# Attention with causal mask on eight cores: narrow key blocks put together in one score bank, mask products ahead of the score products

**Profiler page.** One profiled execution on the slowest core, in us unless ns is written; L12 is line 12 of the kernel. 1 busy time (PEld: TensorE's weight loads), 2 busy tenths in 40 slices (PEclk: granted clock), 3 DMA queues, 4 the chain that ended last, 5 costly groups with the idle time before them and its releaser, 6 DMA issues. The chain is left out here.

```text
span 502.3 us, 7962 instructions; the slowest of 8 cores (494.7 to 502.3 us)
## 1 busy us (share of the span) xinstructions
PE 461.5 (92%) x3066; PEld 335.5 (67%) x3066; DVE 281.5 (56%) x572; ACT 196.7 (39%) x449; POOL 199.5 (40%) x179
## 2 busy tenths in 40 slices
PE   6669799999988999989998999989999969999996
PEld 6538477687667878644573565457677857888884
DVE  2568195395493069696667656535601657743443
ACT  2212614324214563044443445555654353422310
POOL 1450842703515332035304823650821367547400
PEclk9958998998999999999998997999999999999999
DMA  7943066084087299680348434501200623313002
GB/s 188 329 144 103 1 143 213 1 173 184 1 138 175 80 241 210 191 187 22 65 107 169 104 65 91 121 1 32 76 4 1 192 65 125 104 45 84 0 1 84
DMA packets 35145, 53.51 MB, mean 107 GB/s; under 512 B 3088, under 2 KB 12432, under 8 KB 35104
## 3 DMA queue, kind: packets, MB, share of 16 engines
q1 hardware_dynamic: 35040, 52.91, 41.1%
q0 software_dynamic: 32, 0.07, 0.1%
q10 hardware_dynamic: 34, 0.02, 0.0%
HBM read 40.27 MB, written 12.58 MB: 105 GB/s over the span
## 5 line engine op out<-in xcount | busy, mean ns | idle before, releaser
L1282 ACT ACTIVATE probs<-ps_s 128x256 f32<-128x256 f32 (+15 forms) x288 | 83.9, 379 | 100.7 <-PE ps_s L1420 97.2
L1411 PEld LDWEIGHTS ps_s<-q_stack,k_stack 98*128 98x128 f32 x288 | 48.8, 191 | 23.6 <-ACT probs L1282 17.8
L1411 PE MATMUL ps_s<-q_stack,k_stack 98*128 98x256 f32 (+15 forms) x288 | 64.3, 315 | 0.3 <-ACT probs L1282 0.3
L1316 DVE TENSOR_REDUCE mpart<-ps_m 128x1 f32<-128x512 f32 x72 | 47.9, 689 | 25.4 <-PE ps_m L109 25.2
L109 PE MATMUL ps_m<-k_stack,q_stack 96*128 96x512 f32 x120 | 54.4, 459 | 5.6 <-DVE mpart L1316 3.2
L1652 POOL TENSOR_TENSOR w_lo<-w_stage,w_hi 128x512 fp32r<-128x512 f32 x28 | 42.4, 1535 | 30.8 <-ACT w_hi L1677 30.8
L1255 POOL TENSOR_TENSOR pair<-probs 128x480 f32<-128x480 f32 (+3 forms) x48 | 47.2, 1013 | 4.5 <-ACT probs L1282 4.5
L1319 DVE CUSTOM_DVE_ANT_0 junk_b<-ps_m,mask_keys 128x512 bf16<-128x512 f32 x48 | 32.4, 690 | 26.3 <-PE ps_m L109 25.4
L1435 PE MATMUL ps_o<-probs,v_all 128*32 128x256 f32 (+15 forms) x576 | 46.0, 392 | 0.2 <-ACT o_sb L1271 0.2
L109 PEld LDWEIGHTS ps_m<-k_stack,q_stack 96*128 96x128 f32 x120 | 22.9, 193 | 28.1 <-DVE mpart L1316 16.1
L1251 POOL COPY pair<-probs 128x128 f32<-128x128 f32 x12 | 3.5, 291 | 76.8 <-ACT probs L1282 52.5
(11 more groups left out here) (243 smaller groups left out, 1029.1 us busy)
## 6 DMA issues: line engine op xcount, KB each, us to landing
k_stack<-k_scratch SPq DMA_DIRECT2D x48, 256.0 KB, 6.3
k_scratch<-qk_out SPq DMA_DIRECT2D x16, 512.0 KB, 9.2
w_stage<-in_w SPq DMA_DIRECT2D x28, 256.0 KB, 3.0
xtf<-in_xt SPq DMA_DIRECT2D x4, 1024.0 KB, 8.1
xn<-in_x SPq DMA_DIRECT2D x4, 1024.0 KB, 12.3
q_stack<-q_scratch SPq DMA_DIRECT2D x12, 256.0 KB, 7.1
q_scratch<-qk_out SPq DMA_DIRECT2D x4, 512.0 KB, 11.8
nrm<-in_wk SPq DMA_DIRECT2D x1, 1024.0 KB, 15.3
```

Of the source, the lines that this page charges most:

```text
L1282: nc.scalar.activation(probs[n % PROBS][:, h, off:end], ps_s[(HG * n + h) % SCORE_BANKS][:, off:end], ACT.Exp, scale=SCALE).then_inc(exp_d ...
L1316: nc.vector.tensor_reduce(out, ps[:, :], AX.X, ALU.max).then_inc(unit_free, 1)
L1411: mm = pe.matmul(ps[:, off:end], ks[g % 2][0:MROWS, k // CT, h, k % CT * P:(k % CT + 1) * P], qs[g % 3][0:MROWS, h, off:end], start=True, ...
```

**Starting point.**

| what | value |
|---|---|
| time, median of 3 | 508.42 us (508.02 to 510.19) |
| the profiled execution, its time as the span of the slowest core (4) | 502.3 us |
| PE busy over the span | 461.5 us (92%) |
| DVE busy | 281.5 us (56%) |
| ACT busy | 196.7 us (39%) |
| exponentials, L1282 | 288, 83.9 us busy |
| granted TensorE clock, mean of core 4 | 0.961 |

**Reference program.**

```python
x = _L0_cond_ref(x, ...)                      # adapter with an expert chosen by domain, layer norm
h = layernorm(x, gamma1, beta1)
Q, K, V = ...                                 # 16 heads of 32
scores = einsum('bhqd,bhkd->bhqk', Q, K) / sqrt(32)
scores = where(tril, scores, -inf)
attn = softmax(scores, axis=-1)
ctx = einsum('bhqk,bhkd->bhqd', attn, V)
x1 = x + ctx @ Wo + bo
x2 = x1 + gelu(layernorm(x1, gamma2, beta2) @ W1 + b1) @ W2 + b2
return x + g * (x2 - x)
```

**Change tried.** The key blocks of one block of the attention are dealt into "packs": in the blocks of 512 columns, key blocks 0 to 7 stay alone and 8 to 15 become three packs, (8, 9, 15), (10, 11, 12) and (13, 14); group 3's blocks become (0, 1), (2, 3), (4, 5), (6, 7), (8, 9, 15), (10, 11, 12), (13, 14) and (0, 1, 7), (2, 3, 4), (5, 6). The rounds go from 72 to 43. Each round has one exponential a head, 172 where there were 288; the products keep their number and their shapes. The mask's products now come first in the round, behind a wait for all four exponentials of the round before, and the score products add to them. The units are dealt over 43 rounds in place of 72, and sorted by chunk of keys; `keep_pace` works by rounds, and its products go from 16 to 5.

```diff
     def units_of(b):
-        return max_units(b, *blocks[b]) + [("t", b)]
+        return sorted(max_units(b, *blocks[b]), key=lambda u: u[5]) + [("t", b)]
...
-    steps = [(b, k) for b in range(NB) for k in range(blocks[b][2] // OWN_ROWS)]
...
+    def packs_of(b):
+
+        left = list(range(blocks[b][2] // OWN_ROWS))
+        packs = [[k] for k in left if pairs_in(b, k)]
+        left = left[len(packs):]
+        while left:
+            pack, room = [], OWN
+            for k in list(left):
+                if width(b, k) <= room:
+                    pack.append(k)
+                    left.remove(k)
+                    room -= width(b, k)
+            packs.append(pack)
+        return packs
+
+    steps = [(b, pack) for b in range(NB) for pack in packs_of(b)]
...
-        work = [blocks[b][2] - offset(n) + 100 for n in own[:-lead]]
+        work = [total(n) + 100 for n in own[:-lead]]
...
-                for c in range(QT):
-                    if c == QT // 2 and b + 1 < NB:
+                for i, c in enumerate(sorted(range(QT), key=lambda c: released(b, c) if reload else c)):
+                    if i == QT // 2 and b + 1 < NB:
                         stack_max(b + 1)
                     if reload:
 
-                        sp.wait_ge(pv_done, first_step[b] + (c + 1) * CT)
+                        sp.wait_ge(pv_done, released(b, c))
...
-                    nc.scalar.activation(probs[n % PROBS][:, h, off:end], ps_s[(HG * n + h) % SCORE_BANKS][:, off:end],
+                    nc.scalar.activation(probs[n % PROBS][:, h, 0:total(n)], ps_s[(HG * n + h) % SCORE_BANKS][:, 0:total(n)],
                                          ACT.Exp, scale=SCALE).then_inc(exp_done, 1)
...
-                mm = pe.matmul(ps[:, off:end], ks[g % 2][0:MROWS, k // CT, h, k % CT * P:(k % CT + 1) * P],
-                               qs[g % 3][0:MROWS, h, off:end], start=True, stop=not diagonal(n))
-                if not diagonal(n):
-                    mm.then_inc(s_done, 1)
+                for k, off, at in pieces(n):
+                    mm = pe.matmul(ps[:, at:at + end - off], ks[g % 2][0:MROWS, k // CT, h, k % CT * P:(k % CT + 1) * P],
+                                   qs[g % 3][0:MROWS, h, off:end], start=(at == 0 and not diagonals(n)), stop=True,
+                                   skip_group_check=True)
+                mm.then_inc(s_done, 1)
 
             def hide(n):
 
-                off = offset(n)
                 for h in range(HG):
-                    pe.matmul(ps_s[h][:, off:off + OWN_ROWS], ident_h[:, :], causal[:, :], start=False, stop=True)\
-                      .then_inc(s_done, 1)
+                    if n:
+                        pe.wait_ge(exp_done, HG * (n - 1) + h + 1)
+                    for at in diagonals(n):
+                        pe.matmul(ps_s[h][:, at:at + OWN_ROWS], ident_h[:, :], causal[:, :],
+                                  start=(at == diagonals(n)[0]), stop=False, skip_group_check=True)
...
-                narrow = b == NB - 2 and blocks[b][2] - offset(n) <= P
+                narrow = b == NB - 2 and total(n) <= 2 * P
...
                 todo = share[n]
+                hide(n)
                 for h in range(HG):
                     scores(n, h)
                     if h % 2 and h // 2 < len(todo):
                         unit(todo[h // 2])
-                if diagonal(n):
-                    hide(n)
```

More of the change, by code:

```diff
@@ L1039, in units_of @@
     def units_of(b):
-        return max_units(b, *blocks[b]) + [("t", b)]
+        return sorted(max_units(b, *blocks[b]), key=lambda u: u[5]) + [("t", b)]
     units = [u for b in range(1, NB) for u in units_of(b)]
     number = {u: i for i, u in enumerate(units)}
-    steps = [(b, k) for b in range(NB) for k in range(blocks[b][2] // OWN_ROWS)]
-    first_step = [steps.index((b, 0)) for b in range(NB)]
-    last_step = [first_step[b] + blocks[b][2] // OWN_ROWS - 1 for b in range(NB)]
-    def offset(n):
-        b, k = steps[n]
-        return max(blocks[b][1], k * OWN_ROWS)
@@ L1054, in diagonal, with first_column, width, pairs_in @@
[L1054 to L1065, removed]
+    def first_column(b, k):
+        return max(blocks[b][1], k * OWN_ROWS)
+    def width(b, k):
+        return blocks[b][2] - first_column(b, k)
+    def pairs_in(b, k):
+        return blocks[b][2] - blocks[b][1] == OWN and k < BLOCKS // 2
@@ new lines, in attend, with place, pieces, total @@
+    first_step = [min(n for n, (a, _) in enumerate(steps) if a == b) for b in range(NB)]
+    last_step = [max(n for n, (a, _) in enumerate(steps) if a == b) for b in range(NB)]
+    def place(n):
+        return n - first_step[steps[n][0]]
+    def pieces(n):
+        b, pack = steps[n]
+        at, out = 0, []
+        for k in pack:
+            out.append((k, first_column(b, k), at))
+            at += width(b, k)
+        return out
+    def total(n):
+        b, pack = steps[n]
+        return sum(width(b, k) for k in pack)
@@ new lines, in diagonals, with in_pair, released @@
+    def diagonals(n):
+        b = steps[n][0]
+        return [at for k, off, at in pieces(n) if k * OWN_ROWS >= blocks[b][1]]
+    def in_pair(n):
+        b, pack = steps[n]
+        return pairs_in(b, pack[0])
+    def offset(n):
+        return first_column(steps[n][0], steps[n][1][0])
+    def released(b, c):
+        return 1 + max(n for n in range(first_step[b], last_step[b] + 1)
+                       if any(k // CT == c for k in steps[n][1]))
+    closing = [n for n in range(len(steps)) if in_pair(n) and steps[n][1][0] % 2]
@@ L1246, in add_pair @@
                 first, second = probs[(n - 1) % PROBS], probs[n % PROBS]
-                i, end = pair_number[n], blocks[steps[n][0]][2]
+                i, lo, mid = pair_number[n], offset(n - 1), offset(n)
                 pool.wait_ge(exp_done, HG * n)
@@ L1250, in add_pair @@
                     pool.wait_ge(pv_done, closing[i - 1] + 1)
-                pool.tensor_copy(pair[:, :, offset(n - 1):offset(n)], first[:, :, offset(n - 1):offset(n)])\
-                    .then_inc(pair_added, 1)
+                pool.tensor_copy(pair[:, :, lo:mid], first[:, :, 0:mid - lo]).then_inc(pair_added, 1)
                 for h in range(HG):
                     pool.wait_ge(exp_done, HG * n + h + 1)
-                    pool.tensor_tensor(pair[:, h, offset(n):end], first[:, h, offset(n):end], second[:, h, offset(n):end],
+                    pool.tensor_tensor(pair[:, h, mid:OWN], first[:, h, mid - lo:OWN - lo], second[:, h, 0:OWN - mid],
                                        ALU.add).then_inc(pair_added, 1)
-            for n, (b, k) in enumerate(steps):
+            for n, (b, pack) in enumerate(steps):
                 if n in pair_number:
                     add_pair(n)
-                if b and k == LAG + 2:
+                if b and place(n) == min(LAG + 2, last_step[b] - first_step[b]):
                     divide(b - 1)
@@ L1271, in take_values @@
                 nc.scalar.activation(o_sb[:, columns(b)], ps_o[:, columns(b)], ACT.Copy).then_inc(o_taken, 1)
-            for n, (b, k) in enumerate(steps):
-                off, end = offset(n), blocks[b][2]
+            for n, (b, pack) in enumerate(steps):
                 if n >= PROBS:
@@ L1278, in _ @@
                     if in_pair(n - PROBS):
-                        act.wait_ge(pair_added, (HG + 1) * (pair_number[n - PROBS + (n % 2 == 0)] + 1))
+                        act.wait_ge(pair_added, (HG + 1) * (pair_number[n - PROBS + (steps[n - PROBS][1][0] % 2 == 0)] + 1))
                 for h in range(HG):
                     act.wait_ge(s_done, HG * n + h + 1)
-                    nc.scalar.activation(probs[n % PROBS][:, h, off:end], ps_s[(HG * n + h) % SCORE_BANKS][:, off:end],
+                    nc.scalar.activation(probs[n % PROBS][:, h, 0:total(n)], ps_s[(HG * n + h) % SCORE_BANKS][:, 0:total(n)],
                                          ACT.Exp, scale=SCALE).then_inc(exp_done, 1)
-                if b == last_block[1] + 1 and k < KD:
+                if b == last_block[1] + 1 and place(n) < KD:
+                    k = place(n)
                     act.wait_ge(wo_loaded, 16 * KD)
                     nc.scalar.activation(in_parts(wos[0][:, k, :]), in_values(v_all, 0, k), ACT.Copy).then_inc(wo_hi, 1)
[L1287 to L1291, removed]
+                if b == last_block[2] + 1 and n > last_step[b] - KD // 2:
+                    for i in range(2 * (n - last_step[b]) + KD - 2, 2 * (n - last_step[b]) + KD):
+                        act.wait_ge(w1_loaded, 16 * KD)
+                        nc.scalar.activation(in_parts(late.w1_hi[:, i, :]), in_values(v_all, 2, i), ACT.Copy)\
+                          .then_inc(w1_hi_done, 1)
+                if place(n) == LAG - 1 and b:
                     take_values(b - 1)
@@ L1359, in _ @@
                 unit(u)
-            for n, (b, k) in enumerate(steps):
-                if k == LAG and b:
+            for n, (b, pack) in enumerate(steps):
```

(32 more changed lines are left out.)

**Effect.** Slower: a run takes 1.0% more time than it did.

The changed kernel takes 513.46 us (median of 20 executions) and the kernel before 507.54 us: slower by 1.0%, a ratio of 1.0101 with a 95% interval of 1.007 to 1.0132. The profiled execution took 511.89 us, the span of its slowest core (7) being 510.1 us. The medians are of all executions; the ratios leave out those in which the cores of one die ran over 1% longer than the other's at a lower granted clock.

A forecast was written before the change was run, and what follows sets the result against it. The prediction took TensorE to bound the attention, busy 50.5 of 53 us in the first block's stretch. Gains of -7.2 us, less +2.5 and +1 us given back, made net -3.7 us: 504.7 us, range 499.5 to 510.

The forecast's parts named there:

- packs, fewer fillers and seams, earlier exponentials: Attention on TensorE: fewer fillers save 3.4 us, fewer seams 2.3, exponentials starting inside the score products 1.5; together -7.2 us.
- maxima behind the K chunk: Block ends: next block's row maxima go out behind a K chunk released two rounds before the block ends, +1 us.
- waits for VectorE's ring of two banks, with the squeezed units: Wide rounds: units dealt over 7 rounds instead of 10, through two banks VectorE must empty, +2.5 us over three blocks.
- sum: Whole kernel: gains of -7.2 us, with +2.5 and +1 us given back, net -3.7 us.
- the rival: Attention: VectorE paces all wide rounds, maxima land late, TensorE's clock drops after those stalls; about 512 us, slower 0.15.
- The bound and the gain: Attention: TensorE bounds, busy 50.5 of 53 us; the 116 exponentials that go are off the path; gains -7.2 us.
- a seam: Between rounds on TensorE: some 0.08 us for the turn to another kind; 29 rounds go, 2.3 us saved.
- some 5 units a round: Wide rounds: a block's units dealt over 7 rounds instead of 10, some 5 each; +2.5 us over three blocks.
- The path to the other side: Attention: VectorE paces all wide rounds, maxima late at two block ends, TensorE's clock drops; about 512 us, slower 0.15.

**Why the prediction was wrong.**

I forecast 504.7 us (499.5 to 510), faster; the kernel became 1.0% slower. The main cause is that the filling work, which makes the next block's row maxima ("units"), was squeezed into fewer rounds, 34 to 38 units over seven rounds instead of ten in the first two blocks, and that TensorE's waits for VectorE there brought its granted clock down: a median of 29.0 us of the attention ran at half clock where it had been 3.4. The new dealing and sorting of the units alone, put into the kernel before, made it 2.16% slower, its attention 186.4 us instead of 174.7.

The attention's 7.4 us more, split by the runs. "VectorE's part halved" means that it takes each unit's maxima over 256 of the 512 columns; "maxima sent early" that the finished row maxima go out ahead of the load of the second K chunk (768 KB). All are medians over the cores of one profiled execution each, not all on the same chip, and each step is a difference of kernels:

| step | predicted | measured | from |
|---|---|---|---|
| packs, fewer fillers and seams, earlier exponentials | -7.2 us | -8.4 us | 168.5 to 160.2, VectorE's part halved in both, maxima sent early |
| maxima behind the K chunk | +1 us | +6.4 us | 160.2 to 166.5, VectorE's part halved in both |
| waits for VectorE's ring of two banks, with the squeezed units | +2.5 us | +9.4 us | halving it gives 15.6 us in the changed kernel, 6.2 before |
| sum | -3.7 us | +7.4 us | 174.7 to 182.1 |

- **The step that failed is the clock, which the sum put at nothing.** I named the clock in the rival alone, and priced the squeezed units as waits. As waits they were small: on core 5 TensorE's waits for VectorE, to 330 us, went from 5.0 us (3.2 + 1.8) to 6.9 (3.5 + 3.4). But the granted clock fell to half behind them, that is from 2.4 to 1.2 GHz. In the third block it fell on all eight cores, 1.5 to 2.1 us after one wait of 1.9 us for VectorE. In the first block it fell on seven cores around short waits: on core 5 two of 0.23 and 0.22 us lay in the 2 us ahead of the fall, and from the mask's products of round 1 to ahead of round 3's last units it took 20.16 us against 12.97 on core 6, whose clock stayed whole. Over the cores of one kernel the attention grows by 0.39 us per microsecond at half clock, so I estimate the clock at 10 us of loss. At full clock I estimate the changed attention some 3 us shorter than before (170.5 against 173.3), near the -3.7 us of my sum. That the clock costs this is shown by cores 5 and 6, with the same instructions and the same waits ahead; that the units' load on VectorE brings it down, by the halving of VectorE's part in the changed kernel: the time at half clock went from 29.0 to 6.8 us and the attention from 182.1 to 166.5. Why the short waits of the first block do it on one core and not on another stays open. The Trainium skill, "TensorE: Matmul & The Clock Gate", section "What's actually happening", describes a gate that activity opens and idleness shuts. The changed kernel's trace agrees in that the clock had two levels, 1.00 and 0.50, and fell behind the waits; it does not agree in that core 5 then stayed at half for 20.5 us while TensorE was counted busy for 19.10 of 20.16, and there the measurement decides.
- **The price of the late maxima was mis-sized too.** The row maxima of the next block are sent behind the load of a K chunk, and I put 1 us for both block ends. The two waits were 3.6 to 4.6 us together, on every core, and the clock was at half for 3.4 us around the first on all eight cores and around the second on seven: together 6.4 us. With VectorE's part halved, cores with no other drop took 166.0 to 166.7 us with the maxima behind the chunk and 159.1 to 159.4 us with them ahead and no drop. In the changed kernel, sending them ahead moved the ratio to the kernel before from 1.010 to 0.998. The Trainium skill, "DMA: Bandwidth & Descriptors", section "Queues, rings and completion order", says that each DMA engine takes a ring's descriptors in order; the trace is in line with it: 16 KB of maxima sent at 260.73 us behind 768 KB let TensorE on at 265.73.
- **The bound and the gain were right.** TensorE sets the pace of the attention, and ScalarE, with 8.8 us less of exponentials, only idled longer; no run takes the exponentials away alone. Group 3's two blocks, where eleven filler products and 14 of 29 rounds went, fell from 42.53 to 36.68 us on core 6. That a seam, the turn from one round's products to the next kind, costs 0.08 us was an estimate and was not measured alone.
- **My count of units was too even.** I took some 5 units a round for three blocks; that holds for the first two, and the third has 22 over its seven rounds, about 3 a round.
- **The path to the other side was right in two of its three parts, with too small a chance.** I had named it (VectorE paces the wide rounds, maxima late at two block ends, the clock drops: about 512 us) and gave slower 0.15. The late maxima and the drops came. That VectorE paces the wide rounds is not what the trace shows: in rounds 1 to 3 on core 6 it was busy 10.74 of 12.97 us, TensorE 11.58, and TensorE waited for it only now and then. The kernel before had a drop of 3 us near the start of its second block on five of eight cores (on core 5 behind a wait of 2.03 us for VectorE), which was a reason to price a wait by what it does to the clock.
- **The order of the mask was not the main cause.** With the mask's products behind the scores again the changed kernel took 1.0102 of the kernel before (1.0013 to 1.0191), where it is 1.0101 with them ahead.

**What to carry to other kernels.**

When rounds are merged, whatever was dealt out by rounds is dealt anew: check the filling work of the other engines, and the order of the DMA queue, against the new rounds before counting the gain. Here the merged rounds were worth 8.4 us of attention (with VectorE's part of a unit halved), and two by-products of the renumbering cost 15.8, by the same runs. Price a wait of TensorE not at its own length but with the clock that may fall behind it, and send small transfers that a block start needs ahead of the large ones that nobody needs yet.

**What the runs showed of the hardware.**

- The granted clock can fall on one core and stay on another with the same instructions and waits: in the first block core 6 of the changed kernel had waits of 0.24, 0.20 and 0.17 us where core 5 had 0.23, 0.22 and 0.18, and kept 1.00. What decides it stays open. Behind the single wait of 1.9 us in the third block it fell on all eight.
- A microsecond at half clock cost the attention 0.38 to 0.39 us, by the eight cores of either kernel, and not a whole half, as part of that time TensorE stood waiting or issued products that the clock does not set; this last is argued and not measured.
- Once fallen, it stayed at half for 10 to 21 us in the first block, though core 5's TensorE was busy 19.10 of 20.16 us of that stretch by the profile; at the block ends it was back after 3.4 us. A half-clock product counts as busy, so busy time hides the loss; the same instructions in two cores side by side show it (64 in 20.16 us, 65 in 12.97).
- Halving VectorE's work on the row maxima alone made the kernel before 1.7% faster, though VectorE was busy 56% of the span: it was off the bound as an average, and on the path wherever a unit waited for one of its two banks.
